# Image rows on other partitions, with five transfers per image instead of three

**Profiler page.** The page is one execution under the profiler, slowest core; times in us unless marked ns, Lnnn a source line. Parts: engine busy times, 40 slices in busy tenths (PEclk is TensorE's granted clock), DMA queues, the critical chain, the costliest instruction groups (busy, mean ns, idle before and its releaser), DMA issues.

```text
span 501.6 us, 5449 instructions
## 1 busy us (share of the span) xinstructions
PE 395.4 (79%) x1673; PEld 268.0 (53%) x1673; DVE 363.1 (72%) x731; ACT 285.7 (57%) x501; POOL 137.4 (27%) x181
## 2 busy tenths in 40 slices
PE   2795295999789898968665498991798899888994
PEld 2574142444334446846333398991576577666753
DVE  2882574884959579669778522378999899999986
ACT  1494584985979699768988800031346352544321
POOL 6000000000000016021332000048454476656756
PEclk9799598899899999985777689997599899999998
DMA  7969999979998893380000019530000000000001
GB/s 248 229 172 222 238 224 233 227 208 228 222 221 230 221 235 157 120 128 0 1 1 0 1 23 145 99 71 4 1 0 2 21 2 21 22 22 21 2 22 45
DMA packets 78099, 53.79 MB, mean 107 GB/s; under 512 B 29254, under 2 KB 77078, under 8 KB 77846
## 3 DMA queue, kind: packets, MB, share of 16 engines
q1 hardware_dynamic: 77126, 52.92, 44.4%
q10 hardware_dynamic: 944, 0.53, 0.4%
HBM read 51.11 MB, written 5.47 MB: 113 GB/s over the span
## 4 chain that ended last, share of the span: by engine, by line
DVE 28%; SPq 25%; PE 18%; ACT 12%; issue 10%; DMA 4%; POOL 1%; DVEq 0%; POOLq 0%; ACTq 0%
SPq L261 23%; DVE arena L834 10%; PE ps L1583 6%; PE ps L1492 5%; ACT ring L1180 5%; ACT arena L1225 5%; DVE arena L1387 2%; DMA arena<-toeplitz_copies 2%; PE ps L1000 2%; SPq L284 2%; DMA toeplitz_rows<-arena 2%; PE ps L1002 1%; PE ps L1001 1%; DVE arena L796 1%; DVE arena L715 1%
## 5 line engine op out<-in xcount | busy, mean ns | idle before, releaser
L1492 PE MATMUL ps<-ring,w_patch 128*128 128x512 f32 (+1 forms) x420 | 155.6, 529 | 30.5 <-ACT ring L1180 28.7
L1180 ACT ACTIVATE ring<-arena 32x512 f32<-32x512 f32 (+1 forms) x150 | 146.8, 978 | 38.9 <-issue 34.1
L1492 PEld LDWEIGHTS ps<-ring,w_patch 128*128 128x128 f32 x420 | 81.5, 198 | 104.6 <-issue 80.6
L1332 DVE COPY ring<-arena 84x1536 f32<-84x1536 f32 (+1 forms) x70 | 89.0, 1352 | 51.5 <-DMA arena<-in_x_dram 46.2
L834 DVE COPY_PREDICATED arena<-arena,ps 128x512 f32<-128x512 int32 x99 | 72.1, 733 | 7.8 <-ACT arena L664 0.7
L1000 PE MATMUL ps<-w_hi,ring_hi 128*128 128x512 f32 x132 | 59.7, 452 | 7.3 <-DVE arena L834 7.3
L1112 POOL MEMSET arena<- 64x1024 f32 x8 | 9.7, 1252 | 178.1 <-ACT ring L1180 178.0
L664 ACT ACTIVATE arena<-ps,arena 128x128 f32<-128x128 f32 x132 | 37.5, 367 | 29.2 <-PE ps L1002 29.0
L1002 PE MATMUL ps<-w_hi,ring_lo 128*128 128x512 f32 x132 | 53.5, 405 | 0.0
L1001 PE MATMUL ps<-w_lo,ring_hi 128*128 128x512 f32 x132 | 53.3, 404 | 0.0
L1225 ACT ACTIVATE arena<-ps,stat 64x192 f32<-64x192 f32 x80 | 47.9, 599 | 7.9 <-DVE stat L1374 7.1
(11 more groups left out here) (168 smaller groups left out, 496.9 us busy)
## 6 DMA issues: line engine op xcount, KB each, us to landing
arena<-in_x_dram SPq DMA_DIRECT2D x192, 196.0 KB
arena<-toeplitz_copies SPq DMA_DIRECT2D x48, 128.0 KB, 3.8
toeplitz_copies<-toeplitz_rows SPq DMA_DIRECT2D x1, 3072.0 KB
out_dram<-h SPq DMA_DIRECT2D x14, 128.0 KB, 2.4
arena<-in_L_tok_W_dram SPq DMA_DIRECT2D x1, 1176.0 KB, 6.6
con<-in_constants_dram SPq DMA_DIRECT2D x1, 297.5 KB, 3.0
arena<-in_L_attn_W_proj_dram ACTq DMA_DIRECT2D x1, 256.0 KB, 6.8
arena<-in_L_attn_W_filt_dram ACTq DMA_DIRECT2D x1, 192.0 KB, 7.0
```

The source lines that it names most:

```text
L1180: return act.activation(to, src, ACT.Copy)
L1332: dve.tensor_copy(ring_columns(n, t1 - t0), main_columns(g, t0, t1, p)).then_inc(mains_ready, 1)
L1492: ins = pe.matmul(ps[:, g % 2, t0:t1], w_patch[:, p, q], ring[:, n % RING, q, 0:t1 - t0], start=(p == 0 and q == 0), stop=(p == NPC - 1 an ...
```

**Timings so far.**

| | before |
|---|---|
| median of 3 runs | 504.43 us |
| the profiled execution's own time | 503.41 us |
| its span in the profile | 501.6 us |
| TensorE busy | 395.4 us (79%) |
| VectorE busy | 363.1 us (72%) |
| ScalarE busy | 285.7 us (57%) |
| GpSimd busy | 137.4 us (27%) |
| moved by DMA in the span | 53.79 MB |

**Computes.**

```python
patches = X.reshape(B, C, N_PATCHES, PATCH, N_PATCHES, PATCH)
patches = patches.transpose(0, 2, 4, 1, 3, 5).reshape(B, N_PATCHES * N_PATCHES, IN_D)
tokens = jnp.einsum('bpi,hi->bph', patches, W) + b
...
return tokens * pos_embed[None, :, :]
```

**Change tried.** The rows of channel 2 go to partitions 0 to 27 in order. Partitions 28 to 31 are a gap, filled with zeros once for each slot by a small transfer. Channels 0 and 1 go to partitions 32 to 87: row 2e + u of channel c is on 32 + 4e + 2c + u, so that each of them takes two transfers of 14 rows, in steps of four partitions. The weights get the same order, by four instructions of VectorE in place of one. Everything that took partitions 0 to 83 takes 0 to 87.

```diff
--- before.py
+++ after.py
@@ -28,6 +28,8 @@
 TOK = NP * NP
 SEQ = TOK + 1
 ROWS = C * PATCH
+TOP = 88
+GAP = slice(PATCH, P // 4)
 GI = 8
 GT = GI * TOK
 NG = B // GI
@@ -155,7 +157,7 @@
         mean_w = arena[:, a0:a0 + P]; a0 += P
         pos_raw = arena[0:TOK, a0:a0 + HID]; a0 += HID
         f_rows = arena[:, a0:a0 + ST * RHO].rearrange("p (i r) -> p i r", i=ST); a0 += ST * RHO
-        w_rows = arena[:, a0:a0 + ROWS * PATCH]; a0 += ROWS * PATCH
+        w_rows = arena[:, a0:a0 + TOP * PATCH]; a0 += TOP * PATCH
         assert a0 <= 2 * XG
         ew_raw = arena[:, 2 * XG:2 * XG + E * HID]
         sw_raw = arena[0:E, 2 * XG + E * HID:2 * XG + E * HID + HID]
@@ -254,15 +256,28 @@
         def turned_columns(b):
             return ps[:, b % WT_BANKS, :].rearrange("p (k f) -> p k f", f=HID)
 
-        def load_images(eng, g, slot):
-
-            for i in range(GI):
+        def load_images(eng, g, slot, half):
+
+
+            for i in range(half * GI // 2, (half + 1) * GI // 2):
                 for c in range(C):
-                    eng.dma_start(
-                        x_raw[c:ROWS:C, slot, i * XI:(i + 1) * XI].rearrange("p (h w) -> p h w", h=NP),
-                        x_src[g * GI + i, c]).then_inc(images_loaded[slot][2 * i // GI], 16)
-
-        X_LOADED = GI // 2 * C * 16
+                    to = x_raw[:, slot, i * XI:(i + 1) * XI].rearrange("p (h w) -> p h w", h=NP)
+                    if c == C - 1:
+                        eng.dma_start(to[0:PATCH], x_src[g * GI + i, c]).then_inc(images_loaded[slot][half], 16)
+                        continue
+                    for u in range(2):
+                        eng.dma_start(to[P // 4 + 2 * c + u:TOP:4], x_src[g * GI + i, c, u:PATCH:2]
+                                      ).then_inc(images_loaded[slot][half], 16)
+
+        def zero_gap(eng, slot):
+
+            z = CONST_COLS["even_before"][0]
+            zeros = bass.AP(consts.tensor, offset=consts.offset + HV * CONSTS.shape[1] + z,
+                            ap=[[CONSTS.shape[1], GAP.stop - GAP.start], [0, XG // IMG], [1, IMG]])
+            eng.dma_start(x_raw[GAP, slot].rearrange("p (n w) -> p n w", w=IMG), zeros).then_inc(images_loaded[slot][0], 16)
+
+        X_LOADED = GI // 2 * (2 * C - 1) * 16
+        GAP_ZEROED = 16
 
         def banks_of(n):
 
@@ -294,7 +309,7 @@
         x_chunk = x_raw.rearrange("p s (t j) -> p s t j", j=PATCH)
         def chunk_rows(q):
 
-            return min(P // 4, ROWS - q * (P // 4))
+            return min(P // 4, TOP - q * (P // 4))
 
         def by_vector_too(p):
 
@@ -306,13 +321,13 @@
 
         def wait_for_images(eng, g, t0, t1):
             for half in range(t0 // HT, t1 // HT):
-                eng.wait_ge(images_loaded[g % 2][half], (g // 2 + 1) * X_LOADED)
+                eng.wait_ge(images_loaded[g % 2][half], (g // 2 + 1) * X_LOADED + (GAP_ZEROED if half == 0 else 0))
 
         def main_columns(g, t0, t1, p):
-            return x_chunk[0:ROWS, g % 2, t0:t1, p * PQ:(p + 1) * PQ]
+            return x_chunk[0:TOP, g % 2, t0:t1, p * PQ:(p + 1) * PQ]
 
         def ring_columns(n, w):
-            return ring[0:ROWS, n % RING, :, 0:w].rearrange("p q t -> p t q")
+            return ring[0:TOP, n % RING, :, 0:w].rearrange("p q t -> p t q")
 
         def extra(eng_copy, n, g, t0, t1, p, ready):
 
@@ -1060,7 +1075,9 @@
         def _(sp):
             sp.dma_start(con[:], consts).then_inc(constants_loaded, 16)
             sp.dma_start(w_raw, tok_w).then_inc(patch_weights_loaded, 16)
-            load_images(sp, 0, 0)
+            zero_gap(sp, 0)
+            for half in range(2):
+                load_images(sp, 0, 0, half)
 
             sp.wait_ge(prepared_by_scalar, A_F)
             sp.dma_start(toep_rows.rearrange("i a v r -> (a v) i r"), f_rows).then_inc(toeplitz_rows_stored, 16)
@@ -1070,7 +1087,9 @@
             sp.wait_ge(patch_weights_by_scalar, 3)
             sp.wait_ge(patch_weights_by_vector, 3 + 2 * PQ)
             sp.wait_ge(toeplitz_rows_stored, 16)
-            load_images(sp, 1, 1)
+            zero_gap(sp, 1)
+            for half in range(2):
+                load_images(sp, 1, 1, half)
             sp.dma_start(ew_raw.rearrange("p (e d) -> p e d", e=E), expert_w.rearrange("e f d -> f e d")).then_inc(expert_weights_loaded, 16)
             sp.dma_start(sw_raw, switch_w).then_inc(expert_weights_loaded, 16)
             sp.dma_start(stat[:, 64:64 + E], bass.AP(switch_b.tensor, offset=switch_b.offset, ap=[[0, P], [1, E]])
@@ -1080,7 +1099,8 @@
                 sp.wait_ge(mains_ready, copied)
                 sp.wait_ge(extras_by_scalar, extras_before(copied, False))
                 sp.wait_ge(extras_by_vector, extras_before(copied, True))
-                load_images(sp, g, g % 2)
+                for half in range(2):
+                    load_images(sp, g, g % 2, half)
             sp.dma_start(
                 toep_copies.rearrange("i a z v r -> (i a) z (v r)"),
                 toep_rows.rearrange("i a v r -> (i a) (v r)").unsqueeze(1).to_broadcast([ST * 2, COPIES, HV * RHO])
@@ -1158,7 +1178,7 @@
             act.wait_ge(rings_zeroed, 1)
             for b in (0, 2, 4):
                 act.wait_ge(patch_weights_turned, b + 1)
-                act.activation(w_columns[0:ROWS, b * CK:(b + 1) * CK], turned_columns(b)[0:ROWS], ACT.Copy
+                act.activation(w_columns[0:TOP, b * CK:(b + 1) * CK], turned_columns(b)[0:TOP], ACT.Copy
                                ).then_inc(patch_weights_by_scalar, 1)
 
 
@@ -1271,17 +1291,23 @@
             prep(dve.memset(mean_w, 1.0 / HID))
             prep(dve.memset(f_rows, 0.0))
             dve.wait_ge(patch_weights_loaded, 16)
-            dve.tensor_copy(w_rows.rearrange("p (r c j) -> p r c j", c=C, j=PATCH),
-                            w_raw.rearrange("p (c r j) -> p r c j", c=C, j=PATCH)).then_inc(patch_rows_ordered, 1)
+            dve.memset(w_view[:, GAP], 0.0).then_inc(patch_rows_ordered, 1)
+            dve.tensor_copy(w_view[:, 0:PATCH], w_raw[:, (C - 1) * PATCH * PATCH:].rearrange("p (r j) -> p r j", j=PATCH)
+                            ).then_inc(patch_rows_ordered, 1)
+            for c in range(C - 1):
+                dve.tensor_copy(
+                    w_view[:, P // 4:TOP].rearrange("p (e n) j -> p e n j", n=4)[:, :, 2 * c:2 * c + 2],
+                    w_raw[:, c * PATCH * PATCH:(c + 1) * PATCH * PATCH].rearrange("p (e u j) -> p e u j", u=2, j=PATCH)
+                    ).then_inc(patch_rows_ordered, 1)
             dve.wait_ge(rings_zeroed, 1)
             for b in (1, 3):
                 dve.wait_ge(patch_weights_turned, b + 1)
-                dve.tensor_copy(w_columns[0:ROWS, b * CK:(b + 1) * CK], turned_columns(b)[0:ROWS]).then_inc(patch_weights_by_vector, 1)
+                dve.tensor_copy(w_columns[0:TOP, b * CK:(b + 1) * CK], turned_columns(b)[0:TOP]).then_inc(patch_weights_by_vector, 1)
             for b in (5, 6):
                 dve.wait_ge(patch_weights_turned, b + 1)
                 k0 = max(MAIN - b * CK, 0)
                 if k0:
-                    dve.tensor_copy(w_columns[0:ROWS, b * CK:MAIN], turned_columns(b)[0:ROWS, 0:k0]).then_inc(patch_weights_by_vector, 1)
+                    dve.tensor_copy(w_columns[0:TOP, b * CK:MAIN], turned_columns(b)[0:TOP, 0:k0]).then_inc(patch_weights_by_vector, 1)
                 p0 = b * CK + k0 - MAIN
                 for q in range(PQ):
                     a, r = q * (P // 4), chunk_rows(q)
@@ -1450,13 +1476,13 @@
         def _(pe):
 
             pe.wait_ge(constants_loaded, 16)
-            pe.wait_ge(patch_rows_ordered, 1)
+            pe.wait_ge(patch_rows_ordered, 1 + C)
             for b in range(NCK):
                 if b >= WT_BANKS:
                     before = b - WT_BANKS
                     pe.wait_ge(patch_weights_by_vector if before % 2 else patch_weights_by_scalar, before // 2 + 1)
                 for k in range(CK):
-                    ins = pe.transpose(ps[0:ROWS, b % WT_BANKS, k * HID:(k + 1) * HID], w_view[:, :, b * CK + k], ident)
+                    ins = pe.transpose(ps[0:TOP, b % WT_BANKS, k * HID:(k + 1) * HID], w_view[:, :, b * CK + k], ident)
                 ins.then_inc(patch_weights_turned, 1)
 
             pe.wait_ge(small_loaded, 16 * N_SMALL)
```

**Outcome.** Change in run time: +15.8%.

The kernel after takes 582.69 us (582.38 to 584.06, 4 runs) against 504.13 us for the kernel before in the same comparison: a ratio of 1.158, 95% interval 1.154 to 1.162. It is 78.6 us slower. The profiled execution spans 581.0 us, against 501.6 us.

The account below looks back on a forecast made before the run. The prediction took SyncE's queue of image issues as the limit: 128 more at 0.86 us, 110 us at most, less about 4 us and 12 us or more, stated as about 88 us, so 592 us, range 545 to 602.

Parts of the forecast that it names:

- The price of a half transfer: SyncE's image issues: half the rows would not halve the issue; each new three-dimensional transfer still costs 0.86 us.
- The way by which the kernel would have stayed near 502 us: Image issues: cost follows row pieces, half transfer about 0.42 us, image 2.5 us as before; 502 us, no own chance given.
- the one in between: Image issues at 0.63 us each, as for the Toeplitz form: about 545 us, no own chance given.
- the predicted 110 us: SyncE's queue while images load: 128 more issues at 0.86 us add 110 us at most.
- the wait behind the Toeplitz rows: Wait of 7 us should shrink by about 4 us, as less data is queued ahead.
- the end of the stage: ScalarE's copies behind the loads: only the last half group, some 13 us, is left, giving back 12 us or more.
- two small ones: The additional transfers that fill the gap, counted as small, with no time of their own.

**Why the prediction was right, and where its terms were off.**

**The main cause.** The change is slower because it puts 128 more transfers on one queue that was already issuing almost without a pause (4.9 us of waits for a free slot in all), and an issue costs its time whatever it moves. In the changed kernel a half channel's issue takes 0.81 us, as a whole channel's did before. Splitting the transfers alone, with all rows left where they were, took 592.2 us against 504.0 us. Adding two transfers of 1.8 KB per image, which nothing reads, took 590.0 us against 502.4 us. Neither moved rows nor smaller transfers of real data are needed for the loss.

**The price of a half transfer.** The prediction held that half the rows would not cost half the issue, because transfers of very different sizes had shown similar issue times. That was right: 811 ns at the median after, 810 before, and the tiny transfers also 810. The way by which the kernel would have stayed near 502 us, with issues in proportion to their pieces, falls with these three numbers, and so does the one in between, 0.63 us for each issue and 545 us.

**The third channel.** The prediction priced all five transfers at 0.86 us. This term was too high for one of them: on partitions side by side its issue takes 0.555 us, so 64 x 0.26 = 17 us of the predicted 110 us never came. In the run that split the transfers but left the rows in steps, the third channel kept its 810 ns, and the kernel took 592.2 us instead of 582.7 us.

**The sum.** It was added up wrong. The terms as written, 110 us of issues less 4 and 12 us, give 94 us and so 598 us, not the stated 88 us and 592 us; "12 us or more" doesn't price the other 6 us. Nearly as much came from a term that the prediction didn't have: SyncE's waits for a free slot, 4.9 us before, fell to 0.3 us. With all issues at 0.81 us, as the prediction priced them, the kernel took 592.2 us: 109 us of issues more, and about 21 us given back, at the wait behind the Toeplitz rows (4.3 us), at the slots (4.9 us) and at the end of the stage (11.4 us). That this is the predicted 592 to a few tenths is partly luck.

**The opposite error at the start.** The forty issues of the first eight images took from 2.08 to 38.7 us, 36.6 us, where they take 8 x 4.04 = 32.3 us without hindrance. Single issues were held for up to 2.5 us. The prediction had no term for this; it ate about 4 us of the 17 us. It counted the gap transfers as "two small ones", and the traces point at them. Each is 224 KB into four partitions, and behind each of them, and nowhere else among the image loads, the DMA stays busy while its rate falls to less than half. The changed kernel behind its two gap transfers:

```profile
10.00:18.00 8.00, 7.17 (x37) 5.88 (x36) 4.82 (x9) 1.78 (x3) 0.00 (x0) 1.00 1.02 105
44.00:50.00 6.00, 6.00 (x22) 4.64 (x21) 4.39 (x8) 5.87 (x9) 0.00 (x0) 0.72 0.92 81
```

The kernel before, which has none, in the first of these stretches:

```profile
10.00:18.00 8.00, 6.71 (x37) 5.58 (x35) 5.20 (x9) 1.78 (x3) 0.00 (x0) 1.00 0.97 237
```

In the three kernels without a gap transfer (the one before, the one split on the old rows, the one with tiny transfers) no image issue took over 1.5 us, and both with five issues per image had their first forty done in 34.3 us, the full speed of their queue. In the four with it, single issues were held for 2.5 to 8.4 us. No run leaves out the gap transfer alone, so that it is the cause is a strong hint and not shown.

**What is given back.** The prediction gave back about 4 us at the wait behind the Toeplitz rows and 12 us at the end of the stage. The wait fell from 6.8 to 2.3 us, 4.5 us less. From the last image issue to the end of ScalarE's copies it is 12.8 us after and 24.4 us before, 11.6 us less. ScalarE had been behind the loads before, with 23.7 us of copies still to do; now it sits idle for 14 to 19 us before each of the groups three to seven, and at the last image issue little more than the last half group is left. Added up: 110 us of issues, 17 us less for the third channel, 4.5 and 4.9 us less at the two waits, about 4 us more for held issues, make about 88 us up to the last image issue, where 90.6 us were measured. Less the 11.6 us behind it, this is the 79 us of the result.

**What did not matter.** SyncE waited for none of VectorE's additional weight copies, only 2.3 us for the Toeplitz rows, and everything behind the images takes 292.4 us, before 292.0 us, in spite of the rows up to partition 87. TensorE's mean granted clock up to the last image issue was 0.80 of the 2.4 GHz level, before 0.92, and its busy time there rose; but it was idle for 113 of the 275.8 us of that stretch, and the loads did not wait for it beyond the 0.3 us at the slots, so the clock isn't a cause.

**How far the queue explains it.** With the third channel issued by GpSimd, SyncE's steady groups became 29.9 us shorter, where 28.8 us follow from the removed issues. The whole kernel gained only 13 us (569.7 us): the first two groups were 10.6 us slower, with one issue held for 8.4 us, and 9.0 us more were left at the end, where ScalarE was behind again. The DMA page of the Trainium skill (DMA: Bandwidth & Descriptors), under "Issuing engines are not separate DMA queues", says that a second issuing engine saves only the time to initiate, usually small beside the transfer. The first half agrees with these 29.9 us. The second is the wrong measure here: the transfers overlap (GpSimd's landed 9.6 us after their issue at the median, and it issued one in 0.62 us), while the issues follow one another, and with the DMA's busy share at 0.56 in that stretch of the changed kernel it was the initiating that set the pace.

**What the new rows did by themselves.** Whole transfers on nearly the new rows, with channels 0 and 1 in steps of two, took 516.9 us, 13 us more than the kernel before, in spite of short issues for one channel in three. Their last six groups took 125.0 us, before 128.9 us, at the same DMA share (0.92) and rate (226 and 225 GB/s); the loss lies mainly in the first two groups, where the gap is filled. With all three channels side by side, and two gaps for each slot, it was 544.1 us. The last six groups then took 135.0 us, at 207 GB/s and a DMA share of 0.98, and the first two 68.3 us against 41.8 us before. So rows side by side buy a cheaper issue and pay with a slower transfer, but that is 6 us of these 42; most of the rest came at the start. The SBUF page of the Trainium skill (SBUF — State Buffer), under "Door 1: The DMA port swizzle", says that a transfer's rate depends on how many ports its partitions reach, and that neighbouring partitions share a port in fours. The order of the rates agrees, 207 against 225 GB/s, and the 81 and 105 GB/s behind a transfer into only four partitions would fit; which port was busy is in no trace here. In the changed kernel's steady part a slower transfer would be hidden, as the DMA's busy share is 0.56 there.

**What to carry to other kernels.**

Before splitting a transfer, look at the issuing queue's own timeline: if issues follow each other without a pause, count issues, not bytes. Here each one more held the queue for 0.86 us, whether it moved 196 KB or 1.8 KB, and 128 more cost the kernel 88 us, after what waits elsewhere gave back. When an issue gets cheaper through another placement, look at the DMA's rate at full share in the same stretch, as the limit may only have moved there. And don't take a fill or padding transfer for small unseen; price it too, by their bytes and by how few partitions they go to: here each was larger than a channel of an image, and the stalls gathered behind them.

**What the runs showed of the hardware that was not expected.**

- The time of an issue depends on the pattern of partitions. It is 0.81 us for 28 or 14 rows in steps of two, three, four or six, and 0.55 us at the median for 28 rows side by side between such issues, with the same three dimensions and, for the whole channels, the same bytes. With all three channels side by side single issues took as little as 0.32 us. Why is open.
- An issue can be held back. The same instruction took 0.55 to 0.57 us in a quiet stretch and up to 1.9 us in the first group, and issues of 0.81 us took up to 4.2 us there, 8.4 us beside GpSimd's issues. The longest holds all came in the first two groups of kernels that fill a gap of four partitions.
- Behind a transfer of 224 KB into four neighbouring partitions the core's DMA moved 81 to 105 GB/s at a busy share of 0.92 to 1.02, for 6 to 8 us; in the kernel before such a share meant 225 to 237 GB/s. A busy share alone doesn't tell the rate. That this transfer is the cause was not tested.
- Three transfers in steps of three kept the queue and the DMA loaded almost alike: issues without a pause, and a DMA share of 0.92 at 225 GB/s. Making one issue in three cheaper, with the rows in steps of two, shortened the last six groups by only 3.9 us, where 48 x 0.26 = 12 us of issues less were at hand.
